# Last block of a two-layer decoder: the D product in 128 columns, a one-pass mean of the softplus, and two moved steps

### Which function is being tuned?

```python
# L1_attn on y = layernorm(x)
delta = softplus(y @ W_delta.T + b_delta).mean(-1)     # one number per row
A = -exp(A_log)                                        # 16 states
dA = exp(delta[..., None] * A)
dBx = delta[..., None] * (y @ B.T)
h[t] = dA[t] * h[t-1] + dBx[t]                         # scan over the rows
x = x + h @ C.T + D * y
# L1_xattn on y = layernorm(x)
q = y @ W.T + b
x = x + softmax(q @ info.T) @ info
# L1_ffn on y = layernorm(x): int8 rounding by row, product with int8 weights
x = x + (y_q @ weight_q.T) * y_scale * weight_scale + bias
```

### Which lines change?

The D product multiplies y1T by a diagonal matrix. It used to compute all 256 output columns for each of the two chunks of 128 features; now each chunk computes only the 128 columns where its diagonal lies. The mean of the softplus used to be four products that accumulate zr and za; now GpSimd adds zr to za ahead of it, and two products are left. The input product (B times y1T, use bx) moves on TensorE from behind the y2T transposes to behind the cxT transposes, and its place in the list of banks moves likewise (bx takes bank 3, pv 4, yqT 5, y2T 6). On ScalarE the copy of the first norm's transpose (y1T) moves ahead of the exponentials of the scores.

```diff
-                       [("z", B_), ("pT", E_), ("cxT", C_), ("pv", E_), ("yqT", D_), ("y2T", C_), ("bx", B_),
+                       [("z", B_), ("pT", E_), ("cxT", C_), ("bx", B_), ("pv", E_), ("yqT", D_), ("y2T", C_),
...
 # GpSimd, in a round
                         pool.tensor_tensor(rb[:], x5[:], bias[:].unsqueeze(1).to_broadcast([P, TT, D]), ALU.add
                                            ).then_inc(rb_done.sem, 1)
+                    if b is not None:
+                        pool.wait_ge(*zl_done.at(b))
+                        pool.wait_ge(*R.emptied("z", b))
+                        pool.tensor_tensor(za[:], za[:], zr[:], ALU.add).then_inc(sp_done.sem, 1)
...
 # ScalarE, in a round
                         evacuate("y2T", c, y2T)
                         query_bias(c)
+                    if a is not None:
+                        evacuate("y1T", a, y1T)
+                    if c is not None:
                         act.wait_ge(*max_done.at(c))
...
                         ins.then_inc(R.free_sem("s"), 1)
-                    if a is not None:
-                        evacuate("y1T", a, y1T)
...
 # TensorE
-                def mean_step(b):
-                    claim("dd", b)
-                    for part in (zr, za):
-                        for kc in range(C):
-                            ins = pe.matmul(R.tile("dd")[0:NS, 0:T], lhsT=one_mean[:], rhs=part[:, kc, :],
-                                            start=part is zr and kc == 0, stop=part is za and kc == C - 1)
-                    ins.then_inc(R.full_sem("dd"), 1)
-
                 def skip_product(b):
...
-                            pe.matmul(R.tile("yo")[:, t * D:(t + 1) * D], lhsT=y1T[:, kc, t * P:(t + 1) * P],
-                                      rhs=ddiag[:, kc, :], start=t == 0 and kc == 0, stop=False)
+                            pe.matmul(R.tile("yo")[:, t * D + kc * P:t * D + (kc + 1) * P],
+                                      lhsT=y1T[:, kc, t * P:(t + 1) * P], rhs=ddiag[:, kc, kc * P:(kc + 1) * P],
+                                      start=t == 0 and kc == 0, stop=False)
...
                         turn("cxT", c, cx)
+                    if b is not None:
+                        small("bx", b, lambda kc: bT[:, kc, :], y1T)
                     if e is not None:
                         pe.wait_ge(*R.emptied("pT", e))
...
                     if b is not None:
-                        small("bx", b, lambda kc: bT[:, kc, :], y1T)
                         skip_product(b)
...
-                        pe.wait_ge(*zl_done.at(b))
-                        mean_step(b)
+                        pe.wait_ge(*sp_done.at(b))
+                        small("dd", b, lambda kc: one_mean[:], za)
```

More of the change, by code:

```diff
@@ L1884, in pass_bc @@
                 flag(n) for n in ("hr_done", "hc_done", "hq_done", "x3_done", "y1_done"))
-            zl_done = flag("zl_done")
+            zl_done, sp_done = flag("zl_done"), flag("sp_done")
             hs_done = flag("hs_done")
```

### What did one profiled run look like?

One profiled execution on the slowest core, in us unless ns is written; L12 is line 12 of the kernel. 1 busy time (PEld: TensorE's weight loads), 2 busy tenths in 40 slices (PEclk: granted clock), 3 DMA queues, 4 the chain that ended last, 5 costly groups with the idle time before them and its releaser, 6 DMA issues. The chain is left out here.

```text
span 2073.7 us, 32876 instructions
## 1 busy us (share of the span) xinstructions
PE 1814.2 (87%) x10236; PEld 1292.8 (62%) x10236; DVE 1543.3 (74%) x3079; ACT 1180.3 (57%) x2873; POOL 386.3 (19%) x276
## 2 busy tenths in 40 slices
PE   3478999999999999999999999999974758888985
PEld 2256777777777777777777777776752225555653
DVE  3989787787978778787878878774325784777775
ACT  1125666666666666656656666666772435555552
POOL 1123122121312212131221213112000000222222
PEclk8679999999999999999999999999996778999998
DMA  7422213222121222212132221210002111212221
GB/s 221 103 72 67 71 48 82 63 70 79 52 76 49 80 67 64 79 51 76 51 84 65 67 72 51 74 44 21 6 16 76 55 35 46 82 67 85 71 76 46
DMA packets 80706, 137.77 MB, mean 66 GB/s; under 512 B 6044, under 2 KB 57096, under 8 KB 80392
## 3 DMA queue, kind: packets, MB, share of 16 engines
q1 hardware_dynamic: 79208, 135.86, 22.9%
q10 hardware_dynamic: 1440, 1.18, 0.2%
HBM read 107.66 MB, written 16.78 MB: 60 GB/s over the span
## 5 line engine op out<-in xcount | busy, mean ns | idle before, releaser
L866 DVE TENSOR_TENSOR_SCAN a_state<-a_dT,a_state 128x256 f32<-128x256 f32 x512 | 352.3, 750 | 7.3 <-ACT a_dT L584 0.3
L466 POOL TENSOR_TENSOR a_rstd<-a_var,a_mhalf 128x2 f32<-128x2 f32 x80 | 111.1, 1388 | 852.7 <-DVE a_var L931 423.3
L628 ACT ACTIVATE a_ex<-a_S,a_nmax 128x256 f32<-128x256 f32 x512 | 238.1, 476 | 50.4 <-DVE a_nmax L942 48.7
L647 ACT ACTIVATE a_exT<-a_X 128x512 f32<-128x512 f32 x256 | 153.1, 598 | 185.7 <-PE a_X L1300 184.2
L942 DVE TENSOR_REDUCE a_nmax<-a_S 128x2 f32<-128x512 f32 x256 | 162.6, 676 | 117.9 <-PE a_S L1286 117.9
L637 ACT ACTIVATE a_ex<-a_ex,a_erec 128x256 f32<-128x256 f32 x512 | 217.1, 500 | 7.6 <-DVE a_erec L947 7.6
L858 DVE TENSOR_TENSOR a_state<-a_state,a_kT 128x1024 f32<-128x1024 f32 x128 | 162.9, 1273 | 13.1 <-DMA a_state<-v_scratch 13.1
L1315 PE MATMUL a_V<-a_exT,a_xv 128*64 128x256 f32 x1024 | 141.4, 397 | 34.2 <-ACT a_exT L647 34.2
L1300 PE MATMUL a_X<-a_ident,a_ex 128*128 128x128 f32 x1024 | 157.4, 277 | 11.9 <-ACT a_exT L647 8.8
L877 DVE TENSOR_TENSOR a_rS<-a_state,a_rT 128x1020 f32<-128x1020 f32 x128 | 155.7, 1216 | 8.3 <-PE a_O L1214 3.4
L1300 PEld LDWEIGHTS a_X<-a_ident,a_ex 128*128 128x128 f32 x1024 | 123.8, 141 | 50.5 <-issue 19.2
(11 more groups left out here) (293 smaller groups left out, 3485.1 us busy)
## 6 DMA issues: line engine op xcount, KB each, us to landing
a_state<-v_scratch SPq DMA_DIRECT2D x128, 512.0 KB
a_x<-in_x SPq DMA_DIRECT2D x16, 256.0 KB, 12.0
v_scratch<-a_vT SPq DMA_DIRECT2D x32, 128.0 KB
a_xm<-in_x SPq DMA_DIRECT2D x16, 256.0 KB, 2.7
a_cx<-in_ctx SPq DMA_DIRECT2D x16, 256.0 KB, 2.9
a_xr<-a_xw SPq DMA_DIRECT2D x16, 256.0 KB, 2.5
x_scratch<-a_x SPq DMA_DIRECT2D x16, 256.0 KB, 6.0
y_scratch<-a_y SPq DMA_DIRECT2D x16, 256.0 KB, 2.2
```

The costliest lines, as they stand in the source:

```text
L628: ins = act.activation(ex[n % 4][:, t, :], s_bank[i][:, t * T:(t + 1) * T], ACT.Exp, bias=nmax[:, n, t:t + 1], accum_out=esum[:, n, t:t + 1])
L647: act.activation(exT[i][:], x_bank[:], ACT.Copy).then_inc(x_free.sem, 1)
L866: ins = dve.tensor_tensor_scan(state[u % 4][:, k, :], dT[:, u // NJ, :], state[u % 4][:, k, :], 0.0, ALU.mult, ALU.add)
```

### How long did it take before?

| | us |
|---|---|
| median of three runs | 2080.75 |
| the profiled execution, its own time | 2075.49 |
| its span in the trace | 2073.7 |
| one loop round of the last block (1898.74 to 1919.27) | 20.53 |
| TensorE busy in that round (granted clock 1.00) | 17.96 |
| VectorE busy in it | 15.76 |
| ScalarE busy in it | 11.86 |
| GpSimd busy in it | 4.74 |

### What was predicted before the run?

TensorE with ScalarE's hand-offs was taken to set the pace of a 20.53 us round; 1.65 us off each of 11 loop rounds (18 us) plus 1 us for fill and drain gave 2061.5 us, range 2054 to 2070.

### Did it help?

Run time went down by 1.2%.

The changed kernel took 2053.82 us (median of four, 2052.02 to 2057.63) against 2080.03 us before (median of four, one execution more than in the figure of 2080.75 above); the ratio is 0.9876, interval 0.9859 to 0.9893. A second comparison on another chip gave 2052.54 us (2049.94 to 2053.32) against 2075.43 us, ratio 0.9898, interval 0.9884 to 0.9912. So the change is worth 21 to 26 us, 1.0 to 1.2%.

What follows compares the result with a forecast made beforehand.

Steps and rivals of the forecast that it cites:

- The forecast of a faster kernel: Whole kernel: faster by over 0.2%, chance 0.92; within 0.2% 0.05, slower 0.03.
- The D product: TensorE, last block's loop: 8 instructions of 256 columns take 1.99 us, at 128 columns some 1.15; 0.85 us saved.
- The y1T copy ahead of the exponentials: ScalarE: rounding, Abs and pT copy come about 0.9 us later, using the gap just as the input product fills it.
- The chain's end with Ln: ScalarE's chain from the exponentials through rounding, Abs, pT, Relu, Exp and table load ends about 6.9 us into the round.
- The mean: TensorE: one pair of chunks fewer saves 0.87 us; after a GpSimd add of some 1.3 it starts near 8.4, against 9.6.
- The products for q: TensorE: q takes the input product's bank, freed by VectorE near 11.2 us, so starts near 11.4 against 13.1.
- The gain of the loop: Last block's loop: 1.65 us off each of 11 rounds, 18 us.
- Fill and drain: Rounds outside the loop: 1 us gained, as the add lengthens a chain that TensorE already waits on.
- The strongest slower case: GpSimd add takes 4 us, not 1.3, against VectorE; mean 0.65 us later, 8 us over 12 rounds: 2088.5 us; slower 0.03.

### Why was the prediction right on the side and the round, and 2 to 7 us short of the gain?

The prediction was 2061.5 us, with a range of 2054 to 2070, so a gain of 19 us. The measured median is 2053.82, 0.2 us under the range's lower edge; 0.9876 of the 2080.75 that the prediction started from is 2055.0, inside it. The forecast of a faster kernel held.

**Main cause.** A round of the last block's loop is shorter: 18.82 us for 20.53, which over eleven rounds (with one of 20.55, where the kernel before has one of 21.28) makes 18.23 of the 20.6 us between the traces. The whole gain of a round lies between its first product on TensorE (z) and the product for q: q began 13.14 us into the round before and 11.47 in the changed kernel, and from q to the next z it is 7.39 and 7.35. Taken out of that stretch were 0.93 us by the narrower D product (1.99 to 1.06), 0.87 by two mean products fewer, and the wait of 0.80 ahead of the context product, now filled by the input product. Of these 2.6 us, 0.79 came back as a wait for GpSimd's add ahead of the mean; 1.8 remain, and 1.71 were measured. That wait is also slack, which takes up TensorE work that is put back ahead of it: with the D product alone, the mean alone, the input product alone or the y1T copy alone put back, the short rounds still lasted 18.8 to 18.9 us, and with the D product and the mean put back together the shortest lasted 19.45. The new place of the y1T copy gave nothing in an ordinary round: TensorE waited 0.77 us for that copy ahead of z in both kernels.

Both halves are needed for the total: the two moves alone gave 0.9955 (0.9939 to 0.9972) of the time before, the smaller D product and mean alone 0.9952 (0.9935 to 0.9968), all together 0.9876 and 0.9898 in two comparisons. The two halves' gains add up to 0.0093, itself uncertain by some 0.0024; the interval of the second comparison (0.0088 to 0.0116) includes it, that of the first (0.0107 to 0.0141) does not. So it isn't shown that the whole gives more than its halves.

**The D product, predicted 0.85 us saved.** Right: 0.93 by the durations, 0.76 by the starts of the products behind it.

**The y1T copy ahead of the exponentials, predicted to bring ScalarE's rounding, Abs and pT copy 0.9 us later.** This step held for the rounding alone, which came 0.90 us later in the round. Abs began 2.13 us into it for 2.11, and the pT copy 2.84 in both, because Abs had stood 0.78 us waiting for the z product before:

```profile
1896.00 0.84 ACT L1980 ACTIVATE d_za<-d_R,c_cols 128x256 f32<-128x256 f32 x2 [0.78 <-PE d_R L2201]
...
1896.73 0.60 ACT L1976 ACTIVATE d_pT<-d_R 128x512 f32<-128x512 f32 x1
```

The chain's end with Ln, put at 6.9 us, was right all the same: 6.79, for 6.77 before.

**The mean, predicted to start 8.4 us into the round after a GpSimd add of 1.3 us.** Mis-sized by a third of a microsecond: the add took 1.71 us and the mean began 8.73 us into the round. VectorE's hidden-layer step (0.96 us, begun at 1895.37) was still running when the add started at 1895.75. The add ended 1.13 us after that step; in the changed kernel's round at 1793.27, where the step ended earlier, the add took 1.38 us and ended 1.12 us after it. I had read the add's price from one that ran beside other work.

**The products for q, predicted to start at 11.4 by the bank that VectorE frees.** Right in size, 11.47, but by another limit. VectorE freed the bank at 1900.10, 11.32 us into the round; TensorE came to the products for q with its down product, which ended at 1900.27, and did not wait. A mean 0.33 us later than predicted and a bank that didn't hold it up gave nearly the predicted start, in part by chance.

**The gain of the loop, 1.65 us a round and 18 us in all.** Right: 1.71 in an ordinary round, 18.23 for the eleven.

**Fill and drain, predicted 1 us.** This term failed. The two first rounds became 2.97 us longer (TensorE waits 3.82 us for the add in the first, and its clock is 0.58 in that round against 0.77), the next two gave that back, and the stretch behind the last z product was 2.36 us shorter; net 2.4. The add is only part of the longer start: with the mean put back and no add, the first two rounds were still 1.35 us longer than before. The other 5 or so of the 26 us aren't found in the traces: the stretches ahead of the change differed by 2.8 us the other way, and a second comparison gave a gain of 21 us (0.9898). I take them as spread between executions and chips; that isn't shown.

**What the sum left out.** It took each round as one fixed sequence. The traces have two kinds of long round beside the short ones. In one, VectorE's normalisation of x5 takes 1.80 to 1.86 us instead of 0.74, because its second piece meets GpSimd's add of x5 and the bias. In the other, the z product takes 3.0 to 3.8 us instead of 1.99, at a lower granted clock. In the changed kernel and in all kernels with a part of the change, every loop round of over 19.8 us has one of these marks or both:

| kernel, eleven loop rounds of one trace | mean round, us | long normalisation | long z product |
|---|---|---|---|
| before | 20.59 | 1 | 0 |
| changed (two traces, alike) | 18.94, 18.93 | 1 | 0 |
| D product put back | 19.60 | 3 | 5 |
| mean put back, no add of zr and za | 19.99 | 7 | 8 |
| input product put back | 19.65 | 4 | 2 |
| y1T copy put back | 19.57 | 5 | 4 |
| the two moves alone | 20.23 | 10 | 2 |
| D product and mean alone | 20.05 | 4 | 3 |
| the same, add held back | 19.71 | 0 | 4 |

So a part put back alone cost some 5 to 7 us by the medians (3 to 5 by the ratios against the second comparison, with intervals that still touch the changed kernel's), although its short rounds were no longer.

The Trainium skill, "SBUF — State Buffer", in "SBUF: two separate sides", says that the two engines share a port pair under an exclusive lock, and that whichever starts first, GpSimd's instruction or a VectorE one in a two-port mode or with two inputs in SBUF, holds it for the whole instruction while the other blocks. The durations agree: the long piece ended 0.15 us after the add's end, and where the piece was short the add took 1.48 us for 1.30. Who is first can't be read from the recorded starts: in the rounds shown, the piece's start lies 0.08 us ahead of the add's in both outcomes. With the D product and mean alone, holding the add back until the normalisation had ended moved the ratio from 0.9952 to 0.9922 (medians 2066.54 and 2059.53 us, on two chips) and left no long normalisation, so the collision is a cause of long rounds. The strongest slower case, an add stretched to 4 us by VectorE, named this contention; it stretched the add to 1.71 at most in the changed kernel, and the costlier side of it was VectorE's. That case was also added up wrongly: with 4 us for 1.3 the predicted mean would start at 11.1, 1.5 us later than the 9.6 before, not 0.65; 0.65 comes near only after the 0.87 us of the shorter mean is taken off.

**Left open.** In the rounds with a long z product the granted clock is 0.87 to 0.93, and the product starts at the lower level, 1.2 GHz: over one that took 3.78 us the granted clock was 0.50. Where the D product and mean stood alone, three such products came after TensorE waits of 1.56 us ahead of z and one product of 1.99 us at a clock of 1.00 came after the same 1.56 us; with the D product put back they came after the usual 0.77. They remained in four rounds when the collision was removed. What decides it, and why the full change escapes it in both of its traces, was not settled, and the changed kernel with the add held back was not run. The Trainium skill, "TensorE: Matmul & The Clock Gate", in "A second HAM failure mode: psum-queue depth-cycling", tells of a kernel whose frequent short idle spells swing the clock between its levels; the traces here show such swings, but not that this is their cause.

### What carries over to other kernels?

Where several engines hand a round on to one another, put parts back one at a time and also in pairs, and look at the single rounds of the trace: here each part put back alone looked free in the short rounds (18.8 us), yet only the whole change kept ten of eleven rounds short. When work moves to GpSimd, look at which VectorE instruction starts in the same tenth of a microsecond, on either side, and judge by the durations, not by the order of the starts: with starts 0.08 us apart the same VectorE pair took 0.74 or 1.86 us. Price such an add from a row where it meets the same neighbour: the softplus add took 1.26 to 1.28 us where it met none and 1.71 beside the hidden-layer step. Before forecasting that a step comes later because work was put ahead of it, look whether it was waiting anyway.

### What did the runs show that I had not expected?

- The same pair of VectorE instructions took 0.74 or 1.86 us in one and the same kernel, with GpSimd's add starting less than 0.1 us behind its second piece in both cases; and VectorE's scan of 16x256 took 1.54 us in the changed kernel beside a GpSimd add, for 0.68 before.
- The smaller D product and mean alone had their shortest rounds at 18.84 us, as short as the whole change, and still gave 10 us where the whole gave 21: what the moves added was the number of short rounds. Gains of 9 and 10 us made 21 to 26 together, which within the noise may be no more than their sum.
- The spread between executions may come from such rounds; with one trace for each kernel this isn't shown. The kernel with only the D product and mean ran from 2055.09 to 2071.86 us, the changed one on the same chip from 2049.94 to 2053.32, and the kernel before from 2070.95 to 2081.42.
